# Masking the exponentials of a top-16 attention on GpSimd instead of VectorE

### Which function is being tuned?

```python
x = x + (pos + pos_b[None, :, None]).transpose(0, 2, 1)     # depthwise convolution of 3 taps
qkv = x @ qkv_w.T + qkv_b
...
logits = jnp.einsum('bmd,bpd->bmp', qd * scale, kd)
_, idx = lax.top_k(logits, TOPK)                            # TOPK = 16
k_sel = gather(k, idx)
v_sel = gather(v, idx)
attn = jax.nn.softmax(jnp.einsum('bmd,bmkd->bmk', q * scale, k_sel), axis=-1)
out = jnp.einsum('bmk,bmkd->bmd', attn, v_sel)
...
return out @ wo_w.T + wo_b
```

### What does the change do?

GpSimd gets a program of its own for this stage. For each half of a group it turns the struck scores into ones and zeros in place, clears the padding column of the exponentials, and multiplies the exponentials by the ones and zeros. VectorE signals after each half of its second strike, no longer masks or clears, and waits before the first strike of a group until the products of the group before it are done, because both use the one buffer `left`. The wait counters that carry a second wait on an instruction become one shared semaphore.

```diff
         def strike(turn, source):
             for r in range(32):
                 ins = v.match_replace(left[:, r, 0:TOK], best[turn][:, r, :], source[:, r, 0:TOK], PICKED)
-            third(ins, g.wait_carrier)
+                if turn == 1 and r % 16 == 15:
+                    ins.then_inc(g.f_struck, 1)
+            if turn == 0:
+                third(ins, g.wait_carrier)
...
             if level == 12:
                 third.group(t)
-                v.wait_ge(g.probs_turned, 2 * (kk - 2))
-                v.memset(score[:, :, TOK:SEQ], 0.0)
...
             if level == 13:
+                v.wait_ge(g.probs_ready, 2 * (kk - 1))
+                v.sem_inc(g.wait_carrier, 1)
                 strike(0, copy)
...
-            if level == 16:
-                for half in range(2):
-                    v.wait_ge(g.f_exp_ready, j * 2 - 1 + half)
-                    rows16 = slice(16 * half, 16 * half + 16)
-                    v.scalar_tensor_tensor(score[:, rows16, 0:TOK], left[:, rows16, 0:TOK], 0.5 * (NEG + PICKED),
-                                           score[:, rows16, 0:TOK], ALU.is_lt, ALU.mult).then_inc(g.probs_ready, 1)
                 third.end()
...
+def l2f_pool(g, pool):
+
+    left = l2f_left(g).rearrange("p (r j) -> p r j", j=SEQ)
+
+    def group(t, par):
+        j = t + 1
+        rows = lambda ap: ap.rearrange("p (r j) -> p r j", j=SEQ)
+        score = rows(g.pr[MIDF + par])
+        for half in range(2):
+            rows16 = slice(16 * half, 16 * half + 16)
+            picked = left[:, rows16, 0:TOK]
+            pool.wait_ge(g.f_struck, j * 2 - 1 + half)
+            pool.sem_inc(g.wait_carrier_pool, 1)
+            pool.tensor_scalar(picked, picked, 0.5 * (NEG + PICKED), None, ALU.is_lt).then_inc(g.f_picked, 1)
+            pool.wait_ge(g.f_exp_ready, j * 2 - 1 + half)
+            pool.sem_inc(g.wait_carrier_pool, 1)
+            pool.memset(score[:, rows16, TOK:SEQ], 0.0)
+            pool.wait_ge(g.f_picked, j * 2 - 1 + half)
+            pool.sem_inc(g.wait_carrier_pool, 1)
+            pool.tensor_tensor(score[:, rows16, 0:TOK], score[:, rows16, 0:TOK], picked, ALU.mult).then_inc(g.probs_ready, 1)
+
+    with pool.Fori(0, g.groups // 2) as i:
+        for par in range(2):
+            group(i * 2 + par, par)
...
-        g.wait_carrier, g.wait_carrier_act, g.wait_carrier_pe, g.wait_carrier_pool = (
-            sem("wait_carrier" + n) for n in ("", "_act", "_pe", "_pool"))
+        g.wait_carrier = g.wait_carrier_act = g.wait_carrier_pe = g.wait_carrier_pool = sem("wait_carrier")
...
+            for st in stages:
+                if st in MOE:
+                    moe_pool(g, pool, MOE[st])
+                elif st == "L2F":
+                    l2f_pool(g, pool)
```

More of the change, by code:

```diff
@@ L287 @@
                "L1A": (2 + 2 * NORM_LINKS, 1, 2 + NORM_LINKS + ROUTE_LINKS),
-               "L2F": (NORM_LINKS, 0, 4, 1), "L3A": (NORM_LINKS, 1, 1),
+               "L2F": (NORM_LINKS, 0, 3, 1), "L3A": (NORM_LINKS, 1, 1),
                "L3F": (NORM_LINKS + RSQRT_LINKS + 3, 1, 2 + 4 + RSQRT_LINKS + ROUTE_LINKS)}
@@ L2636, in more_semaphores @@
         sem("m_" + n) for n in ("down_done", "latent_ready", "latent_turned", "latentT_ready"))
-    (g.f_conv_done, g.f_conv_ready, g.f_raw_ready, g.f_top_ready, g.f_exp_ready) = (
-        sem("f_" + n) for n in ("conv_done", "conv_ready", "raw_ready", "top_ready", "exp_ready"))
+    (g.f_conv_done, g.f_conv_ready, g.f_raw_ready, g.f_top_ready, g.f_exp_ready, g.f_struck, g.f_picked) = (
+        sem("f_" + n) for n in ("conv_done", "conv_ready", "raw_ready", "top_ready", "exp_ready", "struck", "picked"))
     g.p_k_done, g.p_q_read, g.p_x_ready, g.p_added = (sem("p_" + n) for n in ("k_done", "q_read", "x_ready", "added"))
@@ L2923, in _ @@
             ins_.then_inc(g.v2_ones, 1)
-            for m in MOE.values():
-                moe_pool(g, pool, m)
+            for st in stages:
[3 more added lines that the diff above has]
+                    l2f_pool(g, pool)
         @block.tensor
```

### What does the profiler show before the change?

One profiled execution on the slowest core, in us unless ns is written; L12 is line 12 of the kernel. 1 busy time (PEld: TensorE's weight loads), 2 busy tenths in 40 slices (PEclk: granted clock), 3 DMA queues, 4 the chain that ended last, 5 costly groups with the idle time before them and its releaser, 6 DMA issues.

```text
span 4729.2 us, 100504 instructions
## 1 busy us (share of the span) xinstructions
PE 3922.8 (83%) x34649; PEld 2696.8 (57%) x34649; DVE 2967.1 (63%) x12211; ACT 1874.1 (40%) x3648; POOL 790.2 (17%) x815
## 2 busy tenths in 40 slices
PE   8999979999779699988677777677778888888795
PEld 3444446666567466666544444455456655565695
DVE  6777746666556477763466666699985556765212
ACT  0000036665445344424444434465654433333232
POOL 0000001111145122226500000000000002222353
PEclk9999989999889799989888888787789988988897
DMA  8101000000067111107500000000000000000466
GB/s 353 13 10 20 10 11 15 14 14 14 14 196 215 58 37 37 29 23 217 157 10 13 13 13 4 9 2 1 1 6 0 0 3 17 17 15 19 155 213 212
DMA packets 120824, 258.13 MB, mean 55 GB/s; under 512 B 21198, under 2 KB 64462, under 8 KB 118030
## 3 DMA queue, kind: packets, MB, share of 16 engines
q1 hardware_dynamic: 94862, 202.06, 14.1%
q0 software_dynamic: 25728, 53.53, 3.3%
HBM read 159.03 MB, written 96.47 MB: 54 GB/s over the span
## 4 chain that ended last, share of the span: by engine, by line
PE 52%; DVE 24%; ACT 10%; issue 8%; SPq 2%; DMA 2%; POOL 1%; DVEq 1%; ACTq 0%; POOLq 0%
PE bank L2529 11%; PE bank L1943 5%; PE bank L420 5%; DVE a L1306 4%; PE bank L328 3%; PE bank L349 3%; PE bank L1955 3%; DVE small L1301 3%; PE bank L2325 1%; PE bank L1097 1%; PE bank L371 1%; DVE rm_mid L464 1%; DVE stats L263 1%; PE bank L2320 1%; PE bank L1517 1%
## 5 line engine op out<-in xcount | busy, mean ns | idle before, releaser
L1867 POOL DMA_INDIRECT xs<-pr,where x192 | 187.8, 978 | 2961.3 <-DVE where L2130 2904.3
L2529 PE MATMUL bank<-w_big,pr 128*128 128x512 f32 x1260 | 553.0, 594 | 0.0
L1886 POOL DMA_INDIRECT ys<-qk,y_where x420 | 402.1, 957 | 318.7 <-DVE qk L2224 118.7
L328 PE MATMUL bank<-ones_b 128*128 128x512 bf16 x1440 | 382.7, 394 | 45.3 <-issue 37.1
L2529 PEld LDWEIGHTS bank<-w_big,pr 128*128 128x128 f32 x1260 | 235.3, 191 | 273.0 <-issue 273.0
L1943 PE MATMUL bank<-xT,w_big 128*128 128x256 f32 x1400 | 354.6, 393 | 43.5 <-ACT xT L2017 22.6
L420 PEld LDWEIGHTS bank<-v,pt 128*64 128x64 f32 x5120 | 323.5, 151 | 73.1 <-issue 73.0
L420 PE MATMUL bank<-v,pt 128*64 128x34 f32 x5120 | 331.9, 236 | 39.7 <-issue 28.7
L1943 PEld LDWEIGHTS bank<-xT,w_big 128*128 128x128 f32 x1400 | 252.3, 192 | 94.5 <-ACT xT L2017 38.9
L1867 POOL DMA_INDIRECT xs<-qk,where x192 | 190.4, 992 | 611.3 <-DVE where L2130 560.1
L1955 PE MATMUL bank<-w_big,pr 128*128 128x128 f32 x2240 | 284.2, 275 | 1.4 <-DVE pr L2210 1.4
(11 more groups left out here) (398 smaller groups left out, 8007.3 us busy)
## 6 DMA issues: line engine op xcount, KB each, us to landing
w_big<-in_L3M SPq DMA_DIRECT2D x70, 512.0 KB
xs<-h SPq DMA_DIRECT2D x16, 2112.0 KB, 49.1
w_big<-in_L0M SPq DMA_DIRECT2D x70, 450.0 KB
qk<-xs SPq DMA_DIRECT2D x210, 132.0 KB, 2.4
a<-ys SPq DMA_DIRECT2D x48, 512.0 KB, 4.1
w_big<-in_L1M SPq DMA_DIRECT2D x70, 321.0 KB
ys<-qk,y_where POOLq DMA_INDIRECT x420
tokens<-a SPq DMA_DIRECT2D x7, 576.0 KB, 2.8
```

What stands on the lines that cost most here:

```text
L328: pe.matmul(bank, g.ones_b[:, :], g.ones_b[:, :].unsqueeze(1).to_broadcast([P, GT, P]), start=True, stop=True)
L1867: pool.indirect_dma_start(out=g.xs, out_offset=bass.IndirectOffsetOnAxis(ap=g.where[r][:, 2 * tile + k:2 * tile + k + 1], axis=0), in_=pay ...
L1886: pool.indirect_dma_start(out=g.ys, out_offset=bass.IndirectOffsetOnAxis(ap=g.y_where[c % RING][:, j:j + 1], axis=0), in_=tile_y(g, c)[:, ...
L2529: ins = pe.matmul(g.ps[s][:, 2 + half, :], g.pr[s][0:rows, k * P:(k + 1) * P], w[0:rows, k, half * 512:(half + 1) * 512], start=(k == 0), ...
```

### What were the times without the change?

| | before |
|---|---|
| median of 3 runs (lowest, highest) | 4737.27 us (4731.21, 4738.13) |
| profiled execution, its time and its span | 4731.17 us, 4729.2 us |
| busy over the whole span | PE 83%, VectorE (DVE) 63%, ScalarE (ACT) 40%, GpSimd (POOL) 17% |
| busy from 3,280 to 3,400 us, 120 us inside the stage | PE 87.36 us, DVE 110.24 us, ACT 72.98 us, POOL 0.00 us |

### What was predicted before the run?

The prediction took VectorE to set the pace in the top-16 stage: 4,737 - 37 (masks) - 3 (padding memset) + 2 (VectorE slowed by shared memory) = 4,699 us, likely between 4,684 and 4,722.

### Did it help?

About level: a run takes 0.37% less time than it did.

The changed kernel takes 4718.06 us (median of 7 runs, 4705.73 to 4724.29) against 4734.51 us (median of 7, 4727.14 to 4739.01) for the kernel before. The ratio is 0.9963, with a 95% interval from 0.9953 to 0.9974: 12 to 22 us faster, where 38 us were forecast. The profiled execution took 4717.45 us, its span 4715.6 us.

A forecast was written before the change was run, and what follows sets the result against it.

The forecast's parts named there:

- VectorE sets the pace of the stage, so the masks' time comes off the kernel: Top-16 stage: the chain of waits stays on VectorE with the masks in it, 2.32 us a pair, 37.1 us over 16 groups.
- 37 + 3: Top-16 stage, gain off VectorE's queue: 37 us for the masks, 3 us for the padding memset and idle ahead of it.
- GpSimd has the time: Top-16 stage: GpSimd takes 3.5 us a half, leaving some 5 us before the next strike, so little returns to the path.
- the forecast way to lose: Top-16 stage: GpSimd needs 8 us or more a half, next strike waits 4 us, 64 us lost, 4,761 us; slower: 0.08.
- 2 us off for VectorE slowed while both engines use the same memory: Top-16 stage: VectorE is slowed while it and GpSimd use the same memory, 2 us taken off the gain.

### Why was the prediction wrong in size?

The main cause: the change does take about 34 us off the kernel, and the GpSimd passes that replace the masks give some 17 us of it back, for the most part by holding small VectorE instructions until the running pass ends, which costs 9.7 us in the middle of the stage. With GpSimd's compare and product left out the kernel takes 4700.95 us; with them 4718.06; before the change 4734.5. The direction was right, the gain of 16.5 us less than half of the 38 forecast. The time lies near the upper end of the stated range of 4,684 to 4,722 us, which had no such hold in it: that it fell inside is partly luck.

- *VectorE sets the pace of the stage, so the masks' time comes off the kernel.* Right in the main. The next maxima start on the addition's end, or in every second turn behind 1.45 us of issue, in which VectorE waited for nothing that the profile shows. The kernel without passes is faster by 34 us (23 to 42 by its interval) where 37 + 3 were counted. Of the missing 6 us, 3.4 are such issue time ahead of the maxima (7.2 us before, 10.6 without masks); that the masks had covered it is the likely reason, not shown.

- *GpSimd has the time: its last product comes some 5 us ahead of the strike that waits for it.* The conclusion held, with less to spare, although a half costs 5.1 us and not 3.5, the compare 2.73 us where 1 was guessed. In the timeline of POOL (3,250 to 3,310 us) the passes of a group run from 3,298.48 to 3,308.94 us:

```profile
3298.48 2.73 POOL L1358 TENSOR_SCALAR a<-a 128x1008 f32<-128x1008 f32 x1 [19.11 <-DVE a L1306]
...
3301.40 2.33 POOL L1364 TENSOR_TENSOR a<-a 128x1008 f32<-128x1008 f32 x1
3303.70 2.73 POOL L1358 TENSOR_SCALAR a<-a 128x1008 f32<-128x1008 f32 x1
...
3306.61 2.33 POOL L1364 TENSOR_TENSOR a<-a 128x1008 f32<-128x1008 f32 x1
```

Over the stage the next strike starts 1.8 to 5.3 us after the last product's end and never waits for it, so the forecast way to lose did not come about.

- *2 us off for VectorE slowed while both engines use the same memory.* This is the term that failed: 9.7 us were lost in its place in the middle of the stage. It was set as a small general slowing. There is next to none: maxima take 210 ns on average against 208 before, strikes 208 to 209 against 207 to 208. Instead a few instructions are stopped outright. In the timeline of DVE (3,296 to 3,309 us), beside the passes above:

```profile
3306.07 0.46 DVE L1323 TENSOR_SCALAR rm_mid<-small 128x32 f32<-128x32 f32 x1
3306.52 0.87 DVE L263 BATCH_NORM_STATS2 stats<-h 128x6 f32 x4
3307.53 0.38 DVE L267 BATCH_NORM_AGGREGATE mv<-stats 128x2 f32<-128x6 f32 x4
3307.95 1.02 DVE L240 TENSOR_SCALAR ra<-mv 128x4 f32<-128x4 f32 x1
```

L1323, the scaling of the maxima, 0.19 us long when free, begins during the compare and ends at 3,306.53 us, 0.10 after it. L240, the first step of an inverse square root, 0.17 us when free, begins during the product and ends at 3,308.97, the product at 3,308.94. Over the stage 14 of the 16 L1323 and 10 of the 17 L240 begin beside a pass, and each of them ends within 0.11 us of that pass's end. Since VectorE sets the pace, a hold lengthens the turn: from the first scaling of the maxima to the last, 15 turns, the stage takes 447.8 us before, 423.7 with the change and 414.0 with no passes. So 9.7 us were lost there. The instructions held in these turns are some 14 us longer than when free, by the timeline of DVE; part of that hides idle time that VectorE has anyway, as 2.9 us of issue ahead of the batch statistics without passes, which are 0.2 us with them.

The Trainium skill says in "GPSIMD Engine Reference", section 8, "Key points", that GpSimd shares its SBUF interfaces with VectorE and contends with VectorE instructions in a two-port mode or with two SBUF inputs. The traces agree for two SBUF inputs: with products of 1.87 us on GpSimd a tensor-tensor form of 0.29 us took 1.85 us. Tensor-scalar forms and casts, with one tensor input, are held too; whether they ran in a two-port mode no trace here shows. Maxima, strikes and batch statistics are not held.

- *That it is the moment and not the load* is shown by a pair of runs with two products a half in place of compare and product. Begun when half of the second strike is done, they take 4696.51 us; begun 3.1 us later, with the same passes of 1.87 us, 4716.4 us. In the first L1323 is 0.29 us long at the median, in the second 1.37 us; the 15 turns take 414.8 us and 431.6.

- *Left out of the sum: the last group.* Its masks have no next group to hide behind. In the timeline of PE (3,500 to 3,530 us) the second half of the transposes waits 2.14 us for GpSimd's last product:

```profile
3508.70 1.27 PE L1097 MATMUL bank<-const_sb,a 128*128 128x128 f32 x8 [2.14 <-POOL a L1364]
```

From the last scaling of the maxima at 3,478.4 us to this start it is 30.3 us. Without passes it is 28.5 us, from 3,461.3 to the matching row:

```profile
3489.76 1.09 PE L1097 MATMUL bank<-const_sb,a 128*128 128x128 f32 x8 [1.16 <-ACT pt L1104]
```

So 1.8 us more are lost there. 9.7 and 1.8 make 11.5 of the 17 us between the two medians. The rest stays open: the intervals of the two ratios allow it, and in the one profiled execution of each it lies outside the stage, 4,261.6 us against 4,255.6, where other kernels that hardly differ lie between 4,244.8 and 4,255.0. The merged wait counter is no part of it: alone in the kernel before, it gave 4732.2 us, a ratio of 0.9998 (0.9987 to 1.0008).

### What carries over to other kernels?

Before moving a pass from a busy VectorE to GpSimd, list the VectorE instructions that will run beside it, by form: in these runs tensor-scalar forms, casts between SBUF tiles, and forms with two SBUF inputs could each be stopped for the rest of the pass, however short they are, while maxima, strikes and batch statistics ran on. What it costs depends on the moment more than on the amount: passes placed almost wholly beside instructions of the free kind cost next to nothing in the middle of the stage, and the same passes 3.1 us later cost 20 us. Price GpSimd's operations by a row of that operation, not by a memset.

### What did the runs show of the hardware that was not expected?

- A hold lasts to the end of the running pass, within 0.15 us, in the timelines of these runs, but for one stretch. It is in the changed kernel: a compare begins at 3,445.12 us, and beside it a tensor-tensor form ends at 3,446.28, then a cast (0.23 us), a tensor-scalar form (0.25) and two-input forms run at their free length, all before the compare ends at 3,447.85. Why is open. Holds also caught the casts, and a two-input form, that prepare the next stage: in the timeline of DVE (3,441 to 3,450 us) of the kernel with two products a half begun 3.1 us later these are 1.83, 1.77 and 2.04 us long, beside 0.23, 0.23 and 0.35 us in the kernel before.

```profile
3441.57 1.83 DVE L1063 CAST bias_b<-w_attn 128x128 bf16<-128x128 f32 x1
...
3443.76 1.77 DVE L1065 CAST part_b<-left 128x128 bf16<-128x128 f32 x1
...
3447.42 2.04 DVE L1067 SCALAR_TENSOR_TENSOR bias_b<-part_b,const_sb,bias_b 128x128 bf16<-128x128 bf16 x1
```

- On GpSimd a compare of one tensor with a constant (2.73 us for 1,008 elements) is slower than a product of two tensors (2.33 us), and a product of a tensor with itself takes 1.87 us. Why was not tested.
